# Reordering thirteen attentions: the router and the first attention of layer 1 move forward

### Which function is being tuned?

```python
# block 1
tgt = tgt + _self_attn(_layer_norm(tgt, g1, be1), mask, ...)
tgt = tgt + (memory @ Wg.T + bg)
tgt = tgt + relu(_layer_norm(tgt, g2, be2) @ W1.T + b1) @ W2.T + b2
# block 2
x = _layernorm(tgt, n1_g, n1_b)
...
block_repr = k.reshape(B, nb, BLOCK, D).mean(axis=2)
r = relu(block_repr @ r_w1.T + r_b1) @ r_w2.T + r_b2
keep0 = sigmoid(r[0, :, 0]) > 0.5          # batch 0 alone
allowed = keep0[:, None] & keep0[None, :]  # used for the scores of every batch
...
tgt = tgt + _mha_cross(_layernorm(tgt, n2_g, n2_b), memory, ...)
tgt = tgt + relu(_layernorm(tgt, n3_g, n3_b) @ ff_w1.T + ff_b1) @ ff_w2.T + ff_b2
```

### Which lines change?

The list `ATTENTIONS` has (1, 1) ahead of (0, 4), and (0, 4) ahead of (1, 2). The router's pieces come behind the build of (0, 2) instead of that of (0, 3). Four entries of `AFTER_SHIFT` become 0. All strings of `ORDER` are written anew; each holds the same number of each letter as before. The tensor string is shown whole, of the vector string the lines around the same place, of the others nothing.

```diff
--- before.py
+++ after.py
@@ -70,8 +70,8 @@
-ATTENTIONS = [(0, 0), (0, 1), (0, 2), (0, 3), (0, 4), (1, 1), (1, 2), (1, 3), (2, 1), (1, 4), (2, 2), (2, 3),
-              (2, 4)]
+ATTENTIONS = [(0, 0), (0, 1), (0, 2), (0, 3), (1, 1), (0, 4), (1, 2), (1, 3), (2, 1),
+              (1, 4), (2, 2), (2, 3), (2, 4)]
 AT = {x: g for g, x in enumerate(ATTENTIONS)}
 HEADS = H * len(ATTENTIONS)
...
 ORDER = {
     "tensor": (
-        "uububbubbuubbusbubusstusbtasbttsbusasstabbusataattuutassstautsatausatssautsausuttuasstatatstaasftsas"
-        "fbattassbbfsfttfftsababassttafbabtasaffsttssfafftaftftasafsfsfttbsasfaftsatfsaftfsfsftaatfbbaatfsfff"
-        "statsbbtaatafbbstaffsabtsfsfsfafsatfftbfftbsffssatatfbabffsffbftbatsffstafastfbbssaattbbfastffatsast"
-        "afbfftsfsftsfatafasfftaffbstsfaftftsaffatbsatsfftsafftsabbtasatbsbaftsaatffsbtfsasftfatasftsfftassaf"
-        "ftfafstaftsaftsaffttsafsfbtbfasfffstsabbatstabfatbaatsffsbaftfstsaffftfatsbasftffsstaaftbfasftsffatt"
-        "ssfbastasbtafasftatbbsatastsabtsbastsatasbtabtstfaasatbsbstatsfasfsttababstsatabtsatassattsbatastsba"
-        "attasfbbtasaftsfasbtstsbasttaabsstatbsatsatbsatasbtastsastatsabstsbattaafsbtsabstfatftaaastssbtsftas"
-        "astfafastbfsftftaasbtbstaaffstsaftfastfsffasattfasafsttffsfasatbtsbtafsfatsbbasattbataasbstatsbtasfs"
-        "tbasatffastbsbtatasatsbfstbastfafsatatfsfatsfstfsfaftsftsfaatsaffstatfstaafstsfafstfasattfsatsfatsts"
-        "ataaafasttfftaaffaffzfffzzfffffzffffffffffffffffff"
+        "uububbubbububuussbsstsbusbuabbttusstabtbastastastasuuastatsuatustsaausuatutstutusastsaastatsaftatfas"
+        "sabstabbtftassfftfsatbbasttsbfastaabsfsfattffstftasfssfftffsaafftafsfatatfstfafstfsaasfttfsfftaaasbs"
+        "atfbttasffatbafafbatbtffffbffffafbfaffffbbffffbbbssbssttsfbtassfafstbtafstaftsbatsstasabatsbtafsatfs"
+        "fftastafsfftastafftasatsbsfatsffaftsatfastbbfastsatffstftssabtbatasabfbstatassftfsbtsffsbtffaffffast"
+        "fftasaffattasafftstasfsbtaasftfabbsttasbatbasatbsatstabstsbaststsaabbtastaffatsbabttsasfsfatfsafatst"
+        "tbstafassaatsffatbstsfsfabttffafffsatfsfsftaftafbsatffsastftbstbafasttaftsabbtaasbsatsatssbtbsaatast"
+        "atsbstbtaasfbbsatstafftstsaabtstabastasbtbaastsatbsbststasasttaassattfbstsaataftsfstabtasasbtastafst"
+        "asffsttaffatfaffsatfstsftfasffsbattafftasafstfsafstbbatsafftsbbtsatabbsatstaabasttsbsatastbbasatstaf"
+        "bstbstafasfatsbtasbtstasfatastsfafstastafatfstatfsafftsafstfasftsftfsaatasfftastfsfsftatsaafsfstatas"
+        "tastfaatffattfafaafzfffzzffffffzffffffffffffffffff"
...
     "vector": (
...
-        "ttmllbmlmfnmllsbmnlltmmlmsbmllmllmlsmmmllmlmstmlflmltmtslbmlfmnlmlbnnlstmlbmmmlltbsmlmbmllmmbtfltltm"
-        "lmslbmlmfnlbnmlstmlmlmbmsllmlmmtllsmmllmflmlttlmsbmlmlfmlnbsnlmmltbmlmlmslmlmmltllmsmlmlmmllsfmlttbm"
...
+        "tlmmbmllmfnllmbsmlmmtlblsmllmmmlmlmsllmlmmlfnmsttllmmlfmsntlbllmtbnllmsmlbtllsbfnttbfnbtmmmmlmtlmbln"
+        "mlmlsmlmlmblmlsmlmbmllmsmllmmllmslmlmlftmlmttslmlbmmllmflnlmsblmnmlmtlmblmmtlsmllmmsllmlmlfmlsmtlblm"
...
 BUILD_SHIFT = [8, 0, 0, 2, 0, 0, 0, 0, 0, 0, 0, 0, 0]
-AFTER_SHIFT = [0, 0, 0, 0, 0, 1, 0, 0, 3, 3, 1, 1, 1]
-
-ROUTE_AFTER = (0, 3)
+AFTER_SHIFT = [0, 0, 0, 0, 0, 0, 0, 0, 0, 0, 1, 1, 1]
+
+ROUTE_AFTER = (0, 2)
```

More of the change, by code:

```diff
@@ L122 @@
+        "atsbstbtaasfbbsatstafftstsaabtstabastasbtbaastsatbsbststasasttaassattfbstsaataftsfstabtasasbtastafst"
+        "asffsttaffatfaffsatfstsftfasffsbattafftasafstfsafstbbatsafftsbbtsatabbsatstaabasttsbsatastbbasatstaf"
+        "bstbstafasfatsbtasbtstasfatastsfafstastafatfstatfsafftsafstfasftsftfsaatasfftastfsfsftatsaafsfstatas"
+        "tastfaatffattfafaafzfffzzffffffzffffffffffffffffff"
     ),
     "scalar": (
-        "wuwunuwtwuuwbuuwbwuukwbnwwutuwkeuuhuewbhweewhwuhewbuuhebewuhueewwheuwuwhuhwweehwhuuuehuwwehuhueeehhe"
@@ L125 @@
[L125 to L129, removed]
@@ L130 @@
-        "hheefhhegheheehtehhehehehnhetehhefghfgtfgfgntfgfgfgfg"
+        "uwwunwutuwwuunbuuwbwukuwwbwwwuetukhbuuweeubhwehuewhhebeuhwweuwhhweuewhuehuwuwewuhuhuwwewuueuheheheue"
+        "hehehhehnhetttheebhheeeehhbnheethhbeefhghefeeghefeghhfhgheehehtthneeheehhtenhthhefhbngeehtfghfgfgbtt"
+        "nbbtneehethbehefheheehnhebhehgehebfhgheehefhegehhefhegehethehhttehbehehehehebhneehtbhehneftghefgeehe"
+        "fghfhgheheheheethbhheebehhnebhheethehehebhheebehhttheebhheheeheehhnhettnheefhtgheeefhgefeghehfgehhbh"
@@ L131 @@
+        "eehtheehbhehhebnheteehheehehbehehebhehtebhhenehhetehhtehehebehheehheehhbehhetehehehebhehenhethheetfh"
+        "gheehfngeehfegehhfghehtehehethebheehbehhenbhheethhetehheebhehtehbeheehhebenhhteehheefhehghefhgehehef"
+        "hegheefhhgeheheethehehheenhethhefhhgfgtfgfgntfgffggfg"
     ),
     "vector": (
-        "gnuyuutynybuyybyybytyumymumlymbulmmlmbyulmlmsluyumylbuylmlmuslymlmumlsmylmlyuyuymmlylmlslmnlmmmllsmt"
-        "ttmllbmlmfnmllsbmnlltmmlmsbmllmllmlsmmmllmlmstmlflmltmtslbmlfmnlmlbnnlstmlbmmmlltbsmlmbmllmmbtfltltm"
@@ L135 @@
-        "lmslbmlmfnlbnmlstmlmlmbmsllmlmmtllsmmllmflmlttlmsbmlmlfmlnbsnlmmltbmlmlmslmlmmltllmsmlmlmmllsfmlttbm"
[L136 to L139, removed]
+        "gnuyuutnyybuybyyyubmmmtymuylbyumlmyblulmbslmlmmylmulymsluulmymyylmulyuusmuyylmlmylymmllmsnllmmlmlstt"
@@ new lines @@
+        "tlmmbmllmfnllmbsmlmmtlblsmllmmmlmlmsllmlmmlfnmsttllmmlfmsntlbllmtbnllmsmlbtllsbfnttbfnbtmmmmlmtlmbln"
+        "mlmlsmlmlmblmlsmlmbmllmsmllmmllmslmlmlftmlmttslmlbmmllmflnlmsblmnmlmtlmblmmtlsmllmmsllmlmlfmlsmtlblm"
+        "flmnbslmlmmbllsmtlmlmmlmbsllmmbllmtlsmtmlblmlmfmnlnlsmlmlmtstlmmmtllmlmsmllmllmmlbfsmlmtmllbmlnfsmll"
+        "bmlmtsmmllnmlmlmblmslmbmlltmslmlmbmlltfmsltlmlmlmmbsllmmmllmmsllbmlmlmtlsmlmflnmblmlsmlmtlmlnmlmlstl"
+        "mlmmmllslmltmlmlfmsmtlbmlfmlnbmlslmmbllsmtlmltmlmlmsblmtlmlbmmlsfmnmllbmmlltsmmllmlmlslmmllmmlsmllmm"
@@ L140 @@
+        "llmmslmflmtmllfmnslmlmmltsllllstzntffffff"
     ),
     "gpsimd": (
-        "pnkuubunbuurbuubukbuuooupbuoponkuuobnornbfobrffforokbrnonbfrobfnokffbononbforrrfbfofbononbfbrofffobo"
-        "nornbbfforffobornobbnrooboobobnobboboboononbrofobforffbroonbobobnboofbroffrrofonorofoffnfr"
+        "ppnkunuuubkupbrburubbubououuukoonuorbnubrofbfofofnonoknrffofrfobnbnbrbnroffobobffokbrononbfbfrfoofrb"
+        "onbobroobbonnroobfrffofbobnoboobnroboboobobnornffbroffobonbroborobnboofofbroffonoofoffnfrr"
@@ L144 @@
     ),
     "sync": (
-        "mcxkkmkkxmxckxkwmkmkckckkkcckkkkkkckckkkkckksksss"
+        "mmxkkkkmcxwxkcmkxckkckmkkckkkkckkckkkckckskkkksss"
     ),
```

### What does the profiler show before the change?

The page is one execution under the profiler, slowest core; times in us unless marked ns, Lnnn a source line. Parts: engine busy times, 40 slices in busy tenths (PEclk is TensorE's granted clock), DMA queues, the critical chain, the costliest instruction groups (busy, mean ns, idle before and its releaser), DMA issues.

```text
span 503.1 us, 13444 instructions; the slowest of 8 cores (499.0 to 503.1 us)
## 1 busy us (share of the span) xinstructions
PE 452.3 (90%) x4610; PEld 413.0 (82%) x4610; DVE 406.4 (81%) x1264; ACT 403.6 (80%) x934; POOL 217.6 (43%) x308
## 2 busy tenths in 40 slices
PE   3879899899798999999998998898889989999887
PEld 3768787789797988998998986786769978897786
DVE  2646887898598799599788699999998899989522
ACT  4437966889688778988969889899899888997743
POOL 3663441546346615715526545252245432461440
PEclk9966755899899999999999999999999999999999
DMA  7494833222202303112312122225311122220000
GB/s 208 109 169 136 160 103 86 59 80 57 70 14 72 85 4 83 34 38 60 85 38 76 38 65 65 64 64 128 81 27 44 33 75 70 81 64 23 2 22 22
DMA packets 55720, 35.14 MB, mean 70 GB/s; under 512 B 5986, under 2 KB 51939, under 8 KB 55652
## 3 DMA queue, kind: packets, MB, share of 16 engines
q1 hardware_dynamic: 49748, 25.88, 20.4%
q10 hardware_dynamic: 5904, 8.39, 6.9%
HBM read 12.75 MB, written 1.05 MB: 27 GB/s over the span
## 4 chain that ended last, share of the span: by engine, by line
PE 42%; DVE 22%; SPq 8%; issue 8%; ACT 7%; DMA 6%; POOL 5%; ACTq 1%; DVEq 0%; PEldq 0%; POOLq 0%
PE PT L1058 9%; PE T L1016 7%; DVE PL L837 7%; PE T L1018 6%; PE T L1017 6%; DMA KS<-parts 5%; PE SC L1047 5%; SPq L504 4%; DVE PR L818 4%; SPq L506 4%; PE T L988 3%; PE AV L1075 3%; DVE nmax L812 2%; PE T L1095 2%; ACT PR L674 2%
## 5 line engine op out<-in xcount | busy, mean ns | idle before, releaser
L837 DVE TENSOR_TENSOR PL<-PT,PH 128x512 f16<-128x512 f32 (+1 forms) x208 | 131.6, 642 | 16.5 <-ACT PH L661 16.2
L661 ACT ACTIVATE PH<-PT 128x512 f16<-128x512 f32 (+1 forms) x208 | 115.9, 566 | 31.7 <-PE PT L1058 27.4
L1058 PE MATMUL PT<-ident,PR 128*128 128x128 f32 x768 | 126.9, 290 | 9.9 <-DVE PL L837 7.4
L674 ACT ACTIVATE PR<-PR,nmax 128x256 f32<-128x256 f32 (+1 forms) x288 | 121.2, 482 | 9.9 <-DVE nmax L818 9.7
L1058 PEld LDWEIGHTS PT<-ident,PR 128*128 128x128 f32 x768 | 90.4, 148 | 19.8 <-ACT PR L674 11.0
L1047 PE MATMUL SC<-KS,QS 96*128 96x256 bf16 (+1 forms) x416 | 79.1, 278 | 14.8 <-DMA KS<-parts 9.5
L1016 PE MATMUL T<-XH,WH 128*128 128x256 f32 x232 | 74.2, 320 | 2.0 <-DVE XL L857 1.2
L818 DVE CUSTOM_DVE_ANT_0 PR<-SC,mask_add 128x256 f32<-128x256 f32 x160 | 60.7, 419 | 18.1 <-PE PT L1058 9.9
L1075 PE MATMUL AV<-V,PH 128*128 128x49 bf16 x768 | 67.2, 188 | 8.0 <-DVE osum L830 4.3
L594 POOL TENSOR_TENSOR hl<-hf,hh 128x512 fp32r<-128x512 f32 x32 | 41.1, 1284 | 64.5 <-ACT hh L751 64.4
L1075 PEld LDWEIGHTS AV<-V,PH 128*128 128x128 f16 x768 | 54.3, 98 | 15.6 <-DVE osum L830 7.1
(11 more groups left out here) (137 smaller groups left out, 1084.6 us busy)
## 6 DMA issues: line engine op xcount, KB each, us to landing
QS<-parts SPq DMA_DIRECT2D x156, 64.0 KB, 2.8
KS<-parts SPq DMA_DIRECT2D x144, 64.0 KB, 2.7
X<-weights ACTq DMA_DIRECT2D x17, 256.0 KB, 3.6
ctx_tok<-ctx_in SPq DMA_DIRECT2D x9, 256.0 KB, 3.3
spare<-weights ACTq DMA_DIRECT2D x6, 256.0 KB, 3.0
hf<-weights ACTq DMA_DIRECT2D x6, 256.0 KB, 3.9
X<-x SPq DMA_DIRECT2D x5, 256.0 KB, 3.5
mask_add<-mask SPq DMA_DIRECT2D x5, 256.0 KB, 4.2
```

Of the source, the lines that this page charges most:

```text
L661: act.activation(PH[j % RING_T][:, blocks(a), :], PT[j % 2][:, blocks(a), :], ACT.Copy).then_inc(sem("p_high"), 1)
L674: ins = act.activation(probs, scored, ACT.Exp, bias=nmax[:, j % RING_P, qt:qt + 1], scale=-1.0)
L837: dve.tensor_tensor(PL[j % RING_T][:, at, :], PT[j % 2][:, at, :], PH[j % RING_T][:, at, :], ALU.subtract).then_inc(sem("p_low"), 1)
L1058: ins = pe.transpose(PT[j % 2][:, block_of(kc, qt), :], PR[:, j % RING_P, qt, kc * P:(kc + 1) * P], ident[:, :])
```

### What were the times without the change?

| | |
|---|---|
| time, median of 2 runs | 507.13 us (506.82 to 507.44) |
| profiled execution, its own time | 504.91 us |
| its span, slowest core | 503.1 us |
| PE (TensorE) busy | 452.3 us, 90% |
| PEld (weight load) busy | 413.0 us, 82% |
| DVE (VectorE) busy | 406.4 us, 81% |
| ACT (ScalarE) busy | 403.6 us, 80% |
| POOL (GpSimd) busy | 217.6 us, 43% |

### What did the forecast say?

TensorE was taken as the limit around the change, VectorE from 300 to 350 us. Unrecovered idle time +4, refilling +4, fewer build pieces -3 and a hidden wait -1 summed to +4 us, giving 511 us, range 499 to 522 us.

### Faster or slower?

Run time went up by 4.4%.

The changed kernel takes 528.83 us (527.41 to 530.24), the kernel before 507.13 us (506.82 to 507.44). The ratio is 1.0445 with a 95% interval of 1.0381 to 1.0510: it became 21.7 us slower. Ratios compare executions in the faster of two states that this program shows, while a median time is that of all executions, so the two can differ in the last digits. The profiled execution of the changed kernel spans 525.6 us on its slowest core.

A forecast was written before the change was run, and what follows sets the result against it.

The forecast's parts named there:

- The length of the stretch: Between the scores of heads 47 and 48: 32 pieces without scores, 0.85 us each, take some 28 us of TensorE.
- VectorE's idle time in it: Between the scores of heads 47 and 48: 16 letters take VectorE some 12 us, so it idles about 16 us.
- What the stretch costs: Behind the run of 32 pieces: 4 us for idle time only partly taken back, another 4 us for refilling the pipeline.
- is taken back while TensorE stays the limit: After the run of 32 pieces: part of VectorE's about 16 us idle is recovered, leaving a charge of 4 us.
- refilling: At head 48: restarting the head pipeline, two minima of 419 ns then steps of like size, costs another 4 us.
- Four build pieces fewer among heads 32 to 47, -3 us: Heads 32 to 47 lose four b pieces from TensorE's string, which saves 3 us.
- One wait for stacked keys hidden, -1 us: One wait for stacked keys, of 9.5 us such idle time in all, is hidden behind f pieces, saving 1 us.
- The move of 16 feed-forward pieces from heads 96 to 111 into heads 112 to 127, net nothing: Later in the kernel, 16 f move from heads 96 to 111 into heads 112 to 127, netting nothing.
- The other side: 32 pieces without gaps, layer 0's later last feed-forward fills TensorE where VectorE limits: about 500 us; over 2% faster: 0.08.

### Why was the prediction wrong?

The prediction was 511 us with a range of 499 to 522 us; the time is 528.83 us. The direction and the stretch without scores were right. What the heads behind it take back was put far too high, a gain of 3 us did not come, and one cost was missing.

**The main cause** is a stretch of 30.7 us without scores ahead of head 48, in which TensorE works through the router, the build of the attention (0,3) behind it, and 22 feed-forward pieces. Moving the router alone, with the old order of attentions, brought the same stretch and made the kernel before slower by a ratio of 1.0327 (1.0292 to 1.0362), 16.6 us of 507 us. With (1,1) ahead of (0,4) and the strings of before from about head 128 on, the kernel took a ratio of 1.0313 with the stretch and of 1.0096 without it and with strings rewritten up to there; so in that order it costs 11.0 us. Below these lie the 4.9 us of the swap without a stretch, above them up to 6.7 us of the change's own strings at the end, all by the ratios. Every run with the stretch had the same letters there in TensorE's string. Whether the router could come as early with scores among these pieces, or with the build's products ahead of the feed-forward, was not run; so the place of the router and the way the strings were written around it are not separated.

**The length of the stretch: right.** The 32 pieces (22 of the feed-forwards, 10 of router and builds) that stand there on TensorE were put at some 28 us, at an estimated 0.85 us each. From the scores of head 47 to those of head 48 30.74 us passed, and TensorE was busy for 26.94 us of them. Up to 175 us it was hardly idle; nearly all of its 3.8 us of idle time fall at the end of the chain, where the low part of the first queries and keys is split and copied from 175.4 to 188 us.

**VectorE's idle time in it: right.** Some 16 us were forecast; in the stretch it was idle for 14.0 us (busy for 16.72 of 30.74 us).

**What the stretch costs: the step that failed.** The prediction said that part of the idle time "is taken back while TensorE stays the limit", and charged 4 us for it and 4 us for refilling, 8 us together. The router moved alone cost 16.6 us. Behind the stretch TensorE did not stay the limit: VectorE and ScalarE were busy for 14.86 and 15.00 us of 15 us, TensorE's only waits there were for ScalarE, and heads 48 to 63 needed 25.8 us, though only 14 pieces were left among them instead of 34. Head 48 was 30.6 us late there; the 13.3 us that these heads took less than the 39.1 us of the kernel before came back, and from head 64 on nothing more: 30.6 + 25.8 - 39.1 = 17.3 us, the measured lag at head 64. The price of a head could be read from the page of the kernel before:

```profile
L661 ACT ACTIVATE PH<-PT 128x512 f16<-128x512 f32 (+1 forms) x208 | 115.9, 566 | 31.7 <-PE PT L1058 27.4
...
L674 ACT ACTIVATE PR<-PR,nmax 128x256 f32<-128x256 f32 (+1 forms) x288 | 121.2, 482 | 9.9 <-DVE nmax L818 9.7
```

A head of layer 0 takes ScalarE two exponentials (line 674) and one copy (line 661), 2 x 482 + 566 ns or 1.53 us, which is 24.5 us for 16 heads, an estimate from these means. With the forecast 28 us and the 39.1 us of the mixed heads that gives 28 + 24.5 - 39.1 = 13.4 us instead of 8 us. The 31 heads in 50 us from 300 to 350 us would have given 25.8 us for 16, as measured; that is partly luck, as those are heads of layers 1 and 2.

**Four build pieces fewer among heads 32 to 47, -3 us: not seen.** By the letters between the scores of heads 32 and 47 there are five b fewer, but also two f more, which the prediction left out. The scores of head 47 began at 157.2 us in the changed kernel and at 155.2 us in the kernel before, on the slowest core of each, so 2 us later and not 3 us earlier. TensorE was busy for only 3.00 us from 145 to 150 us, and then its granted clock was down (changed kernel, all engines):

```profile
145.00:150.00 5.00, 3.00 (x45) 2.70 (x44) 4.32 (x14) 3.32 (x8) 0.86 (x3) 1.00 0.00 2
150.00:155.00 5.00, 4.64 (x28) 4.27 (x28) 4.46 (x14) 2.29 (x4) 2.81 (x4) 0.52 0.00 0
155.00:160.00 5.00, 5.00 (x32) 4.88 (x31) 3.33 (x12) 1.99 (x4) 2.57 (x5) 0.50 0.01 3
160.00:165.00 5.00, 4.82 (x62) 4.41 (x62) 3.10 (x10) 4.58 (x12) 1.29 (x1) 0.95 0.00 0
```

The router's matmuls fall into this time, on the chain that delays head 48. At most half of the about 10 us at the lower clock could be its cost, 5 us, an estimate from these rows. Right behind the stretch the clock was down once more, 0.78 from 185 to 190 us and 0.88 from 190 to 195 us. Over the whole program the mean granted clock was 0.935 instead of 0.952 (median of cores 0 to 3), and TensorE was busy for 10.5 us longer for the same matmuls; with the attentions swapped, no stretch and the strings of before at the end it was 0.950, and 452.3 us as before. So the lower clock comes for the most part with the stretch; up to 10.5 of the 21.7 us may pass through it, an estimate from the busy times, and no run separated the two.

The share granted, 0.50, is the lower of two levels, 1.2 of 2.4 GHz. The Trainium skill ("TensorE: Matmul & The Clock Gate", the section "HAM oscillation — how this bites in real kernels") describes that waits between bursts of matmuls put TensorE back to the lower clock. The trace agrees in that idle time came first, 2.0 us in the 5 us ahead of the drop; here the wait was for VectorE (2.3 us at most, for the low half of line 837), and not for a DMA as in that section.

**One wait for stacked keys hidden, -1 us: about right.** TensorE's idle time that they ended fell from 9.5 to 7.3 us, on the slowest core of each kernel.

**The move of 16 feed-forward pieces from heads 96 to 111 into heads 112 to 127, net nothing: right only over more heads than it names.** Heads 112 to 127 took 34.3 us instead of 24.1 us, and heads 96 to 111 25.8 us instead of 29.6 us, which is 6.4 us more. Heads 64 to 95, where the attentions were swapped, took 67.5 us instead of 72.9 us, so that from head 64 to 127 the sum is 127.6 us against 126.6 us. That it came out even is in part luck.

**The end: missing from the sum.** From head 192 on the changed strings took 66.0 us instead of 62.4 us. With the old strings back from about head 128 on, this part took 62.5 us and the time fell from 528.83 to 523.31 us. What in those strings costs it was not taken apart. TensorE was busy for 56.05 us there instead of 54.68 us, and from 480 to 500 us its granted clock was 0.91, where it was 1.00 with the old strings.

**The other side**, the last feed-forward of layer 0 filling TensorE where VectorE is the limit, for about 500 us, did not come about. From 300 to 350 us TensorE was indeed fuller (44.85 us instead of 42.91 us), but 25 heads passed instead of 31, and VectorE was busy for only 42.03 us. With the swap, no stretch, an even interleaving and the strings of before at the end the kernel took a ratio of 1.0096 (1.0074 to 1.0119), still slower than before.

### What carries over to other kernels?

When two kinds of work are mixed because they load different engines, the price of separating them, as in this kernel, is the sum of both apart, each at the floor of its own busiest engine, less the time when mixed; idle time is only taken back as far as the engine that stood idle has slack afterwards. Before moving a serial piece (here a router whose bank and order hold up the next build) forward, follow its chain to the first instruction that waits for it, DMA issues and landing included, and ask what the other engines have to do in that time. A single experiment that undoes one part and interleaves anew measures its own interleaving too: with the router put back the kernel took 520.22 us, with the same order, more evenly interleaved and with the strings of before from about head 135 on, 511.83 us.

### What did the runs show of the hardware that was not expected?

The twelve copies of 64 KB that stack the queries and keys of one half of an attention in SBUF cost more by their number than by their landing: one takes 0.58 us to issue and, for the last, 2.81 us from issue to landing, but eleven stand ahead of the last on one queue, 6.9 us on the chain. The Trainium skill ("DMA: Bandwidth & Descriptors", the section "Issuing engines are not separate DMA queues") calls the time to initiate a DMA usually small relative to the DMA itself. The trace agrees for a single copy; in a row of twelve on one queue the issues are the larger part.
